# Two key projection tiles in three f32r passes, half of V's lo part on GpSimd, and a new order of ScalarE and VectorE work ahead of attention

## The diff under test

The second and third key tiles are projected in three f32r passes; the first stays f32. For that the key weights get a hi and a lo part, made in two halves on ScalarE and VectorE. The second half of V's lo part is made by GpSimd, in two pieces of 128x512. ScalarE makes the first half of the context's and the key weights' hi parts before the queries' squares; the first feed-forward unit's hi part moves on ScalarE from before the second exponential to before the third, and VectorE makes the second unit's hi part before the first unit's lo part. On TensorE half of the second value tile moves ahead of the first key tile's transposes. The new buffers lie in memory that the feed-forward parts use later, for which a wait is added.

```diff
--- before.py
+++ after.py
@@ -74,7 +74,7 @@
 
     SLOT_ORDER = [2, 3, 4, 5, 0, 1]
     SLOTS = len(SLOT_ORDER)
-    SLOTS_SPLIT, SLOTS_PROJ = (0, 1), (4, 5)
+    SLOTS_SPLIT, SLOTS_KEYS, SLOTS_PROJ = (0, 1), (2,), (4, 5)
     HI_ON_DVE = (1, 2)
     assert D == KT * P == CHUNK and MTS == 3 and UNITS * CHUNK == 3 * E * FE and FT == KT and GH * QUAD == P and HV <= QUAD
 
@@ -124,6 +124,7 @@
         sb, _ = tensors(split)
         wv_parts = [sb("wv_hi", [P, KT, D], F32R), sb("wv_lo", [P, KT, D], F32R)]
         c_parts = [sb("c_hi", [P, KT, M + M % 2], F32R), sb("c_lo", [P, KT, M + M % 2], F32R)]
+        wk_parts = [sb("wk_hi", [P, KT, D], F32R), sb("wk_lo", [P, KT, D], F32R)]
         split.close()
         sb, _ = tensors(ctx)
         parts = [[sb(f"w_hi{i}", [P, KT, CHUNK], F32R), sb(f"w_lo{i}", [P, KT, CHUNK], F32R)] for i in range(4)]
@@ -194,6 +195,8 @@
         kq_done, v_done = sem("kq_done"), sem("v_done")
         c_hi_made, c_lo_made = sem("c_hi_made"), sem("c_lo_made")
         wv_hi_made, wv_lo_made = sem("wv_hi_made"), sem("wv_lo_made")
+        wk_hi_made, wk_lo_made = sem("wk_hi_made"), sem("wk_lo_made")
+        wv_lo_made_pool = sem("wv_lo_made_pool")
         warm_made, sq_made, sums_made = sem("warm_made"), sem("sq_made"), sem("sums_made")
         guess_made, newton = sem("guess_made"), sem("newton")
         rinv_made, kn_made, q_hi_made, k_hi_made, p_lo_made = sem("rinv_made"), sem("kn_made"), sem("q_hi_made"), sem("k_hi_made"), sem("p_lo_made")
@@ -247,6 +250,8 @@
             if u >= SLOTS:
                 j, which = order[u - SLOTS]
                 eng.wait_ge((g_done, u_done, d_done)[which], j + 1)
+            elif SLOT_ORDER[u] in SLOTS_KEYS:
+                eng.wait_ge(kq_done, len(ITEMS))
             elif SLOT_ORDER[u] in SLOTS_PROJ:
                 eng.wait_ge(tr_done, 2 * len(ITEMS))
             elif SLOT_ORDER[u] in SLOTS_SPLIT:
@@ -323,7 +328,8 @@
 
                     sp.wait_ge(scores_done, STEPS)
                 elif i == RAW_V:
-                    sp.wait_ge(wv_lo_made, 2)
+                    sp.wait_ge(wv_lo_made, 1)
+                    sp.wait_ge(wv_lo_made_pool, KT // 2)
                 elif i == RAW_Q:
                     sp.wait_ge(kq_done, 1)
                 elif i >= RAW_CK:
@@ -360,6 +366,12 @@
             nc.gpsimd.memset(top_s[:, TOP_K:TOP_K + 1], -1.0).then_inc(consts, 1)
             nc.gpsimd.memset(top_s[:, TOP_K + 1:8], -2.0).then_inc(consts, 1)
 
+            for k in range(KT // 2, KT):
+
+                pool.wait_ge(wv_hi_made, 2)
+                nc.gpsimd.tensor_tensor(wv_parts[1][:, k, :], w_v[:, k, :], wv_parts[0][:, k, :].bitcast(F32),
+                                        ALU.subtract).then_inc(wv_lo_made_pool, 1)
+
             layer_scale(rstd_hb, var_h, rstd_h)
 
         CONSTS_SQ, CONSTS_V, CONSTS_TOP = 5, 7, 11
@@ -434,6 +446,12 @@
                     sc.wait_ge(ck_landed[k], 16)
                 nc.scalar.activation(c_parts[0][:, ks, :], ck[:, ks, D:D + M + M % 2], ACT.Copy).then_inc(c_hi_made, 1)
 
+            def key_weights_hi(i):
+                ks = slice(i * KT // 2, (i + 1) * KT // 2)
+                for k in range(i * KT // 2, (i + 1) * KT // 2):
+                    sc.wait_ge(ck_landed[k], 16)
+                nc.scalar.activation(wk_parts[0][:, ks, :], ck[:, ks, 0:D], ACT.Copy).then_inc(wk_hi_made, 1)
+
             def value_weights_hi(i):
                 ks = slice(i * KT // 2, (i + 1) * KT // 2)
                 sc.wait_ge(wv_in[i], 16)
@@ -441,14 +459,16 @@
 
             sc.wait_ge(xt_done, 1)
             nc.scalar.activation(xt[:, :, :].rearrange("p k t -> p (k t)"), v0_bank[:, 0:KT * N], ACT.Copy).then_inc(xt_made, 1)
+            context_hi(0)
+            key_weights_hi(0)
             squares(0)
-            context_hi(0)
             rsqrt_guess(0)
             context_hi(1)
+            key_weights_hi(1)
+            squares(1)
             query_hi()
-            squares(1)
+            rsqrt_guess(1)
             value_weights_hi(0)
-            rsqrt_guess(1)
             value_weights_hi(1)
             squares(2)
             evacuate(0, 0)
@@ -460,9 +480,9 @@
             evacuate(1, 1)
             exps(0)
             copy_v(1)
-            split_hi(0)
             exps(1)
             evacuate(2, 1)
+            split_hi(0)
             exps(2)
             exps(3)
             copy_v(2)
@@ -611,6 +631,12 @@
                 nc.vector.tensor_tensor(c_parts[1][:, ks, :], ck[:, ks, D:D + M + M % 2], c_parts[0][:, ks, :].bitcast(F32),
                                         ALU.subtract).then_inc(c_lo_made, 1)
 
+            def key_weights_lo(i):
+                ks = slice(i * KT // 2, (i + 1) * KT // 2)
+                dve.wait_ge(wk_hi_made, i + 1)
+                nc.vector.tensor_tensor(wk_parts[1][:, ks, :], ck[:, ks, 0:D], wk_parts[0][:, ks, :].bitcast(F32),
+                                        ALU.subtract).then_inc(wk_lo_made, 1)
+
             def value_weights_lo(i):
                 ks = slice(i * KT // 2, (i + 1) * KT // 2)
                 dve.wait_ge(wv_hi_made, i + 1)
@@ -631,16 +657,17 @@
             nc.vector.tensor_scalar(sq_q[:, :, HD:HV], mv_x[:, 1:2].unsqueeze(2).broadcast_to([N, H, 1]), LN_EPS, RMS_EPS,
                                     ALU.add, ALU.mult).then_inc(q_eps_made, 1)
             nc.vector.tensor_copy(id16[:, :], id32).then_inc(id16_made, 1)
+            context_lo(0)
+            key_weights_lo(0)
             sums(0)
             newton_steps(0)
             normed(0)
-            context_lo(0)
             context_lo(1)
+            key_weights_lo(1)
+            sums(1)
             query_lo()
-            sums(1)
+            newton_steps(1)
             value_weights_lo(0)
-            newton_steps(1)
-            value_weights_lo(1)
             normed(1)
             key_parts(1)
             sums(2)
@@ -652,8 +679,8 @@
             key_parts(3)
             evacuate(2, 0)
             evacuate(3, 0)
+            split_hi(1)
             split_lo(0)
-            split_hi(1)
             split_lo(1)
             split_hi(2)
             split_lo(2)
@@ -749,12 +776,22 @@
                     last = nc.tensor.matmul(projected(0), xt[:, k, :], w_q[:, k, :], start=(k == 0), stop=(k == KT - 1))
                 last.then_inc(kq_done, 1)
 
-            def project_k(t, ks=range(KT)):
+            def project_first_keys():
+                t = 0
+                for k in range(KT):
+                    pe.wait_ge(ck_landed[k], 16)
+                    last = nc.tensor.matmul(projected(1), ck[:, k, D:D + MT[t][1]], ck[:, k, 0:D], start=(k == 0), stop=(k == KT - 1))
+                last.then_inc(kq_done, 1)
+
+            def project_k(t, ks):
                 p = ITEMS.index(("k", t))
-                keys = slice(D + MT[t][0], D + MT[t][0] + MT[t][1])
+                r0, rows = MT[t]
                 for k in ks:
-                    pe.wait_ge(ck_landed[k], 16)
-                    last = nc.tensor.matmul(projected(p), ck[:, k, keys], ck[:, k, 0:D], start=(k == 0), stop=(k == KT - 1))
+                    pe.wait_ge(c_lo_made, 2 * k // KT + 1)
+                    pe.wait_ge(wk_lo_made, 2 * k // KT + 1)
+                    for n, (a, b) in enumerate(CASES):
+                        last = nc.tensor.matmul(projected(p), c_parts[a][:, k, r0:r0 + rows], wk_parts[b][:, k, :],
+                                                start=(k == 0 and n == 0), stop=(k == KT - 1 and n == 2))
                 if ks[-1] == KT - 1:
                     last.then_inc(kq_done, 1)
 
@@ -762,7 +799,10 @@
                 r0, rows = MT[t]
                 for k in ks:
                     pe.wait_ge(c_lo_made, 2 * k // KT + 1)
-                    pe.wait_ge(wv_lo_made, 2 * k // KT + 1)
+                    if k < KT // 2:
+                        pe.wait_ge(wv_lo_made, 1)
+                    else:
+                        pe.wait_ge(wv_lo_made_pool, k - KT // 2 + 1)
                     for n, (a, b) in enumerate(CASES):
                         last = nc.tensor.matmul(v_product(t), c_parts[a][:, k, r0:r0 + rows], wv_parts[b][:, k, :],
                                                 start=(k == 0 and n == 0), stop=(k == KT - 1 and n == 2))
@@ -852,16 +892,17 @@
                 last = nc.tensor.transpose(v0_bank[:, k * N:(k + 1) * N], xhat[:, k * P:(k + 1) * P], id32[0:N, 0:N])
             last.then_inc(xt_done, 1)
             project_q()
-            project_k(0, range(2))
-            project_k(1, range(2))
-            project_k(0, range(2, KT))
-            project_k(1, range(2, KT))
+            project_first_keys()
+            project_k(1, range(KT // 2))
+            project_k(2, range(KT // 2))
+            project_k(1, range(KT // 2, KT))
             pe.wait_ge(id16_made, 1)
             stack_transposes(0)
-            project_k(2)
+            project_k(2, range(KT // 2, KT))
             project_v(0)
+            project_v(1, range(KT // 2))
```

(2 more changed lines are left out.)

## The computation

```python
# x (8,100,512), ctx (8,361,512), 32 heads of 16, f32
h = layernorm(x)
q = rmsnorm(heads(h @ Wq.T)); k = rmsnorm(heads(ctx @ Wk.T)); v = heads(ctx @ Wv.T)
x = x + softmax(q @ k.T / 4) @ v
h = layernorm(x)
p = softmax(h @ gate_w.T); top 6 of 16 experts, the others' weights 0
y = sum_e cw[e] * ((silu(h @ w_gate[e].T) * (h @ w_up[e].T)) @ w_down[e].T)   # 352 hidden each
out = x + y
```

## Where the time went without the edit

| what | value |
|---|---|
| time, median of 2 runs | 155.39 us (155.24 to 155.54) |
| the profiled execution's own time, and its span on the slowest core | 154.74 us, 153.0 us |
| spans of the eight cores | 151.1 to 153.0 us |
| TensorE (PE) busy | 141.6 us, 93% |
| VectorE (DVE) busy | 120.6 us, 79% |
| ScalarE (ACT) busy | 97.1 us, 63% |
| GpSimd (POOL) busy | 1.5 us, 1% |
| DMA, mean | 256 GB/s, 39.23 MB |
| granted TensorE clock | 1.0 of full speed on all cores |

### Profiler output for the unedited kernel

How to read it: one execution, slowest core, us unless ns; L and a number is a source line. 1 busy time by engine, 2 the same in 40 slices (tenths; PEclk the granted TensorE clock), 3 DMA queues, 4 the chain that set the end, 5 groups by cost and what they waited for, 6 DMA issues and landing times.

```text
span 153.0 us, 2325 instructions; the slowest of 8 cores (151.1 to 153.0 us)
## 1 busy us (share of the span) xinstructions
PE 141.6 (93%) x909; PEld 95.8 (63%) x909; DVE 120.6 (79%) x158; ACT 97.1 (63%) x99; POOL 1.5 (1%) x16
## 2 busy tenths in 40 slices
PE   6259999998899799999999999999999999999992
PEld 1123454875567377777777776777777776777681
DVE  0400699897996789999998989898998989899341
ACT  3100678379699579994959769494958859490210
POOL 2000000000000100000000000000000000000000
PEclk9999999999999999999999999999999999999999
DMA  4999999999300999999999999999999999500001
GB/s 117 181 312 328 301 326 343 315 356 349 122 4 4 291 272 293 347 334 308 298 364 313 364 343 341 332 345 345 317 347 356 338 328 345 227 0 0 0 0 54
DMA packets 6277, 39.23 MB, mean 256 GB/s; under 512 B 692, under 2 KB 892, under 8 KB 2044
## 3 DMA queue, kind: packets, MB, share of 16 engines
q1 hardware_dynamic: 6268, 39.10, 77.9%
HBM read 38.90 MB, written 0.20 MB: 256 GB/s over the span
## 4 chain that ended last, share of the span: by engine, by line
PE 84%; DMA 5%; ACT 4%; DVE 3%; issue 1%; SPq 0%
PE g_bank L915 20%; PE u_bank L915 20%; PE y_bank L936 18%; PE k_bank L757 7%; DMA w_q<-in_w_qv 5%; PE q_bank L749 4%; PE v_bank L767 4%; PE at_bank L926 2%; PE acc_bank L826 2%; PE s_bank L807 2%; PE tr_bank L785 1%; ACT probs L420 1%; ACT k_t L406 1%; ACT w_hi L378 1%; PE q_bank L767 1%; PE lg_bank L965 1%
## 5 line engine op out<-in xcount | busy, mean ns | idle before, releaser
L528 DVE TENSOR_TENSOR w_lo<-raw,w_hi 128x2048 fp32r<-128x2048 f32 x33 | 74.6, 2283 | 0.1
L378 ACT ACTIVATE w_hi<-raw 128x2048 fp32r<-128x2048 f32 x31 | 57.3, 1912 | 0.0
L498 ACT ACTIVATE a_hi<-at_bank 128x400 fp32r<-128x400 f32 x11 | 5.6, 505 | 25.1 <-PE at_bank L926 25.1
L936 PE MATMUL y_bank<-w_hi,a_hi 128*100 128x512 f32 x40 | 15.8, 395 | 0.0
L936 PE MATMUL y_bank<-w_hi,a_lo 128*100 128x512 f32 x40 | 15.7, 394 | 0.0
L936 PE MATMUL y_bank<-w_lo,a_hi 128*100 128x512 f32 x40 | 15.7, 392 | 0.0
L915 PE MATMUL u_bank<-w_hi,h_hi 128*100 128x512 f32 x44 | 14.4, 408 | 0.0
L915 PE MATMUL g_bank<-w_hi,h_hi 128*100 128x512 f32 x44 | 13.9, 396 | 0.3 <-ACT h_hi L481 0.3
L915 PE MATMUL g_bank<-w_lo,h_hi 128*100 128x512 f32 x44 | 13.8, 394 | 0.0
L915 PE MATMUL g_bank<-w_hi,h_lo 128*100 128x512 f32 x44 | 13.7, 393 | 0.0
L915 PE MATMUL u_bank<-w_lo,h_hi 128*100 128x512 f32 x44 | 13.7, 393 | 0.0
(11 more groups left out here) (135 smaller groups left out, 182.9 us busy)
## 6 DMA issues: line engine op xcount, KB each, us to landing
raw<-in_w_moe SPq DMA_DIRECT2D x33, 1024.0 KB, 16.0
ck<-in_ck SPq DMA_DIRECT2D x4, 448.0 KB, 10.5
w_q<-in_w_qv SPq DMA_DIRECT2D x2, 512.0 KB, 8.3
w_v<-in_w_qv SPq DMA_DIRECT2D x2, 512.0 KB, 13.3
head_sb<-in_head SPq DMA_DIRECT2D x1, 352.0 KB, 3.6
out<-x SPq DMA_DIRECT2D x2, 100.0 KB
```

What stands on the lines that cost most here:

```text
L378: nc.scalar.activation(part(u, 0)[:, :, :], raw[raw_index(u)][:, :, :], ACT.Copy).then_inc(hi_made, 1)
L498: nc.scalar.activation(a_parts[j % 2][0][:, :, :].rearrange("p k t -> p (k t)"), at_bank[:, j % 2, 0:FT * N], ACT.Copy).then_inc(a_hi_made, 1)
L528: nc.vector.tensor_tensor(part(u, 1)[:, :, :], raw[raw_index(u)][:, :, :], part(u, 0)[:, :, :].bitcast(F32), ALU.subtract).then_inc(lo_mad ...
L936: last = nc.tensor.matmul(y_bank[0:N, :], a_parts[j % 2][a][:, f, :], part(u, b)[:, f, :], start=(j == 0 and f == 0 and n == 0), stop=(j = ...
```

## On the chip

The edit hardly moved the run time (+0.46%).

The changed kernel takes 155.40 us at the median, the kernel before, measured beside it 42 times, 154.73 us: ratio 1.0046, 95% interval 1.0032 to 1.0059. That is 0.7 us slower, where 0.45 us faster was forecast.

A forecast was written before the change was run, and what follows sets the result against it. The prediction took the end of attention, set by ScalarE's back-to-back exponentials, as the bound, with feed-forward only shifting. Of 1.4 us saved on TensorE 0.4 to 0.5 reaches the end: 155.4 - 0.45 = 154.9 us, range 154.2 to 155.7.

The forecast's parts named there:

- TensorE's 1.4 us of shorter key matmuls reach attention as 0.5 us at the first scores: Two key tiles at 2.78 us, not 3.48, save 1.4 us of TensorE; 0.5 us of it reaches the first scores.
- the second lo part is ready at about 21.3 us, just when its matmuls want it: Key weights' second lo part on VectorE: ready on time, but delays the query's lo part 1.2 us, query transposes 0.4 us.
- The first halves of the key weights' parts are free: First hi half (1.05 us, ScalarE) and lo half (1.21 us, VectorE) fall while TensorE still projects queries, costing nothing.
- GpSimd takes one lo half back at little cost: GpSimd makes half of V's lo part for VectorE; V's lo parts come near 25.7 us, about 0.2 us after the keys.
- the strongest way to a slower kernel: GpSimd needs 2 us or more per piece or slows VectorE; attention's exponentials start about 0.6 us late, 156.0 us.
- The moved hi part of the first feed-forward unit fills a wait of 0.69 us and opens one of about 0.8 us: In attention on ScalarE: 1.80 us moved before the third exponential; work sum unchanged, fourth exponential's wait filled, an earlier one opened.
- The feed-forward half only shifts: From 53 us on TensorE is busy 46.74 of 47 us, so this half starts earlier but gets no shorter.

## Review

### Why the prediction was wrong

The main cause: once the key weights have lo parts, VectorE's queue and not TensorE's matmuls sets when attention starts, and the change put two operations of 1.22 us into that queue. The changed kernel is 0.46% slower (0.32 to 0.59%). With the three-pass keys and their parts alone, without GpSimd's pieces and without the moved hi part, the kernel was 0.54% slower (0.26 to 0.82%). With only the two lo operations left out of the changed kernel, and as many matmuls and hi parts as in it, the first scores came 18.07 us after the start of the context's first hi part, not 19.85, and the cores at full clock were on average 0.45 us faster than those of the kernel before (GpSimd's pieces and the moved hi part are in that kernel too).

The table counts from two events. A late core, one that starts the squares as soon as its queries end, is read from the end of its queries; a core that waits for the context is read from the start of the context's first hi part. Each value is from the profiled execution, in us to the first scores.

| kernel | from the queries' end, late cores | from the context's first hi part |
|---|---|---|
| before | 17.56 | 17.03 (it follows the squares there) |
| changed | 17.60 | 19.85 |
| three-pass keys alone | 17.39 | 19.65 |
| changed, squares and sums first | 18.55 | 19.25 |
| changed, without the two lo operations | 16.53 (one core) | 18.07 |

- **TensorE's 1.4 us of shorter key matmuls reach attention as 0.5 us at the first scores: wrong, and the step that turned the sign.** The matmuls did get 1.3 us shorter. But with the parts still made and the two key tiles in f32 again, the kernel was at 1.0031 (1.0008 to 1.0053), not slower than with three passes. On late cores the first scores came 17.60 us after the queries' end, before 17.56: nothing was gained where 0.5 us was forecast. On the five cores with early queries they came 1.7 to 3.1 us later than before, counted so.
- **One core stood for eight, and on it the second lo part is ready at about 21.3 us, just when its matmuls want it: right for that core, wrong for the others.** The forecast was worked out on the slowest core of the profiled execution, whose queries were the latest (squares at 15.35 us; the others at 13.41 to 14.73). On the matching late core after the change that lo part ended at 21.06 us, no wait for it shows, and the first scores hardly moved (32.87 and 32.88 us). On five cores TensorE waited 1.0 to 1.8 us for it. Over all eight cores the first scores start 1.49 us later on average, the latest 0.60 us later. The time is that of the slowest core, and with all cores level at 33 us the slowest is later too.
- **The first halves of the key weights' parts are free, since TensorE is still on the queries: right for late cores, wrong for the early ones.** They stand in both queues ahead of the queries' squares and sums; a core whose queries ended at 13.16 us started their squares at 15.28 us. Putting the squares and sums first helped the cores that wait for the context by 0.6 us and cost the late ones 0.95 us (table), and the kernel was at 1.0072 (1.0045 to 1.0099).
- **GpSimd takes one lo half back at little cost: no gain was measured.** With GpSimd's pieces alone the ratio to the kernel before was 1.0021 (0.9996 to 1.0047). VectorE was rid of 1.22 us and lost 2.0 us, since each piece held up one VectorE operation beside it. In the changed kernel the held ones are the cast of the first normed key tile, 0.79 us and not 0.43, and the subtraction, 1.66 and not 0.69; by the table the pieces cost 0.2 us at the first scores. The forecast named this as the strongest way to a slower kernel, with 0.6 us, if a piece needed 2 us or more or VectorE was slowed beside it; the pieces took 2.31 and 1.47 us on core 5, and VectorE was slowed. It is not the main part: without the pieces the loss was as large.
- **The moved hi part of the first feed-forward unit fills a wait of 0.69 us and opens one of about 0.8 us, so it gives nothing: wrong in size.** The two waits came as forecast (0.69 us filled, 0.73 us opened). A third, of 0.73 us before the third copy of V, was left out of the sum and is filled too. Alone the move gave a ratio of 0.9973 (0.9941 to 1.0004), about 0.4 us, and the stretch from the first scores to the first feed-forward matmul fell from 20.79 or more to 19.99 to 20.43 us. In the changed kernel it fell to 20.47 us, and so hid a part of the loss.
- **The feed-forward half only shifts: right.** It takes 99.3 us before and after.

The measured 155.40 us lies within the stated 154.2 to 155.7 us, but by luck: the forecast started from 155.39 us, the median of two executions, and the median of 42 is 154.73 us. From there the same steps give about 154.3 us.

Measured alone, the three parts of the change (three-pass keys, GpSimd's pieces, moved hi parts) are +0.54, +0.21 and -0.27%, together +0.48%, and the whole is +0.46%. Each of the three is known only to about 0.3% either way, so a match this close is partly chance.

### What to carry to other kernels

Before work is moved off the busiest engine, look at every core's trace of the stage and at the queue that receives the work: an engine that shows no wait can be level with another that is as full (VectorE was busy for 16.4 to 18.3 of 20 us here, by core), and 2.4 us put there ate 1.3 us saved. Where the metric is the slowest core and inputs land at different times, an order that makes all cores wait for a later input takes the lead from the early ones; and preparing an operand for a cheaper matmul form pays only if the preparing engine has room ahead of the first use, which VectorE did not have here.

### What the runs showed of the hardware

- A 128x512 subtraction of GpSimd takes about 1.24 us (two in 2.49), and two VectorE operations issued beside such pieces waited nearly to their end: 1.21 and 1.19 us for Newton steps of 0.19 us, which read two SBUF tensors. It goes the other way too. In the changed kernel (core 5, VectorE and then GpSimd) a lo part of VectorE runs first, and GpSimd's first piece takes 2.31 us; the multiplication `kn`, with one input in PSUM, keeps its 0.68 us beside that piece. The cast, with one input in SBUF, is held again (0.79 us, before 0.43):

```profile
24.57 1.22 DVE L643 TENSOR_TENSOR wv_lo<-w_v,wv_hi 128x1024 fp32r<-128x1024 f32 x1
25.70 0.68 DVE L582 TENSOR_TENSOR kn<-k_bank,rinv 128x512 f32<-128x512 f32 x1
26.42 0.79 DVE L598 CAST k_stack<-kn 128x512 f16<-128x512 f32 x1
...
24.62 2.31 POOL L372 TENSOR_TENSOR wv_lo<-w_v,wv_hi 128x512 fp32r<-128x512 f32 x1 [23.16 <-ACT wv_hi L458]
```

The Trainium skill, page "SBUF — State Buffer", section "Who interferes with whom", says that a VectorE instruction with two SBUF inputs contends with a GpSimd instruction that reads SBUF, that the port pair they share is "an exclusive lock", and that the order of issue decides which of the two blocks. By that rule, the trace agrees, in both directions.

- In one execution of the changed kernel TensorE stood still for 0.55 us on core 1 and 0.27 us on core 3 in the middle of attention, with nothing shown that it waited for, and went on at 45.91 us on both. The six other cores have no such gap. What it is stays open. It does not carry the result: core 5, without a gap, has a span of 153.2 us, the slowest core 153.5 us, and the slowest of the kernel before 153.0 us, and the ratio rests on over 40 executions of each kernel and not on this one.
